# A 4096-node graph layer on one core: the first neighbour block's vector work in other slots, three masks in other places

## The chip, the cores and the metric

One core of one Trainium2 chip runs the whole kernel. The metric is the device time of one execution in microseconds. Engines are TensorE (PE in the profile; PEld is its weight load), VectorE (DVE), ScalarE (ACT), GpSimd (POOL) and SyncE (SP), each with an instruction queue of its own, ordered against the others only by semaphores.

## What is computed

Two layers over x (4096 x 512, f32) with a boolean adjacency matrix of 4096 x 4096. Layer 0 is masked attention with 8 heads; this case does not touch it. Layer 1, cut to what matters:

```python
h   = maximum(layernorm(x), 0)                 # x already holds x + attention
Ab  = adj > 0
keep = Ab & (cumsum(Ab, axis=1) <= 64)         # the first 64 neighbours of each row
cnt = keep.sum(axis=1)
nb_mean = (keep @ h) / maximum(cnt, 1)
xj  = leaky_relu(nb_mean @ W_nb.T + b_nb)
xi  = leaky_relu(h @ W_line.T + b_line)
out = x + xi + where(cnt > 0, xj, 0)
```

## The kernel before, in words

The kernel has four program blocks, one after the other, and all engines meet between two blocks: attention_inputs, attention, linear, neighbours. Masks are kept in DRAM (mask_scr, 32 blocks of 128 rows x 4096 keys, bf16; 0 where there is an edge, a large negative number where there is none). They are written there by the attention block with their columns in another order, so that a load takes four DMAs of 256 KB (mask_rows, L743).

**linear** (L769) works on the 32 row blocks as a software pipeline of 35 slots. In slot t, VectorE adds the attention to x (L874), takes the statistics of block t (L877, L880, L882), finishes the layer norm's factors of block t-1 (L310 to L318, L888), and for block u = t-3 makes y_lo (L893), adds the bias (L896), applies the leaky ReLU (L898) and adds into x1 (L901). ScalarE in slot t takes the square root of block t (L912), makes hn of block t-1 (L917), copies the transposed block t-2 out of PSUM (L923) and makes y_hi of block t-3 (L928). TensorE transposes block t-2 (L945) and makes 16 matmuls for block t-3 (L955): y = h W_nb, kept as y_hi + y_lo, and h W_line. SyncE loads x (L824) and the attention (L828) two slots ahead and stores x1 (L833) as acc_scr. The last three slots (32 to 34) only drain. mask_0, a tensor of this block alone, is loaded by SyncE (L858) before its last eight slots; ScalarE turns it into 0/1 edges in edge_0 in the three drain slots (L933, by edges, L763).

**neighbours** (L969) takes one row block per slot, 32 blocks. The order of its work for block u:

- GpSimd loads the mask of block t+2 into one of two mask buffers (the space of weights) once keep of block t is done (L1128, L1123). The masks of blocks 0 and 1 are loaded when the block starts (L1131).
- ScalarE makes the edges in four quarters (L1113). They stand between the copies of the block being multiplied: slot t runs edges(t) quarters 0 and 1, copied(t-2, 1), quarter 2, copied(t-2, 2), quarter 3, copied(t-2, 3), copied(t-1, 0). ScalarE takes them in this order whichever is ready. copied (L1097, L1102) turns a quarter of the transposed keep into f32r for TensorE, two buffers deep.
- VectorE (slot u+1) runs one running sum over 4096 columns (L1057), the total (L1060), the comparison with the mask in two halves (L1065), then the output of block u-2 (L1072 to L1081), then the counts (L1086 to L1090).
- SyncE transposes each half of keep by DMA into turned (L1030), stores the output (L1036) and loads acc (L1040).
- TensorE makes 64 matmuls a block, 16 for each quarter (L1144): keep times y_hi and y_lo.

Of the kernel before, what the change touches and what calls it, by code (L numbers as in the profile page):

```python
# [14 lines left out]
P = 128  # L15
N = 4096
# [730 lines left out]

def aggregate(nc, ctx, x, mask_scr, weights, biases, att_scr, acc_scr, out):

    y_hi = ctx.enter_context(nc.sbuf_tensor("y_hi", [P, NB, D], FR))  # L750
    y_lo = ctx.enter_context(nc.sbuf_tensor("y_lo", [P, NB, D], FR))
    edge_0 = ctx.enter_context(nc.sbuf_tensor("edge_0", [P, N], BF16))
    with ExitStack() as phase:
        linear(nc, phase, x, weights, biases[:, 1, :], att_scr, acc_scr, y_hi, y_lo, mask_scr, edge_0)
    with ExitStack() as phase:
        neighbours(nc, phase, mask_scr, weights, biases[:, 0, :], acc_scr, y_hi, y_lo, edge_0, out)
# [12 lines left out]
def linear(nc, ctx, x, weights, b_line, att_scr, acc_scr, y_hi, y_lo, mask_scr, edge_0):  # L769
# [6 lines left out]
    def sem(name):  # L776
# [5 lines left out]
    x1 = sb("x1", [P, R, D])  # L782
    att = sb("att", [P, A, H, DH])
# [5 lines left out]
    mask_0 = sb("mask_0", [P, N], BF16)  # L789
# [5 lines left out]
    s_id, s_m0, s_e0, s_x1, s_bn, s_ag, s_var, s_std, s_ln, s_scale, s_h, s_t, s_ht, s_yl, s_yhi, s_ylo, s_lb, s_lk, s_acc = (  # L795
        sem(k) for k in ("id", "m0", "e0", "x1", "bn", "ag", "var", "std", "ln", "scale", "h", "t", "ht", "yl", "yhi",
# [4 lines left out]
    s_st = [sem(f"st{b}") for b in range(R)]  # L801
    AHEAD = 2
# [14 lines left out]
    with nc.Block() as block:  # L817
        @block.sync
        def _(sp):
# [3 lines left out]
            def load_x(t, r):  # L823
                sp.dma_start(x1[:, r, :], x_rows[bass.ds(t, 1)].rearrange("o p c -> (o p) c"))\  # L824
                    .then_inc(s_xld[r], 16)
# [5 lines left out]
            def store(t, r):  # L831
                sp.wait_ge(s_acc, t + 1)
                sp.dma_start(acc_scr[bass.ds(t, 1)].rearrange("o p c -> (o p) c"), x1[:, r, :])\  # L833
                    .then_inc(s_st[r], 16)
# [22 lines left out]
            for r in range(TPB):  # L857
                sp.dma_start(mask_0[QT * r:QT * r + QT, :].rearrange("i (a c) -> i a c", c=TW),  # L858
                             mask_rows(mask_scr, 0)[r]).then_inc(s_m0, 16)
            for i in range(R):  # L860
                slot(NB // R - 1, i)
            for t in range(NB - LAST - 1, NB):
                store(t, t % R)
            for r in range(R):
                sp.wait_ge(s_st[r], 16 * (NB // R))

        @block.vector
        def _(dve):
            def slot(t, i):
                if has(t):  # L870
                    r, b = i % R, i % 2
                    dve.wait_ge(s_xld[r], 16 * ((t >> 3) + 1))
                    dve.wait_ge(s_ald[i % A], 16 * ((t >> 2) + 1))
                    dve.tensor_tensor(x1[:, r, :], x1[:, r, :], att[:, i % A].rearrange("p h d -> p (h d)"),  # L874
                                      ALU.add).then_inc(s_x1, 1)
                    dve.wait_ge(s_x1, t + 1)
                    dve.bn_stats(stats[:, b, :], x1[:, r, :]).then_inc(s_bn, 1)  # L877
# [12 lines left out]
                u, r, b = t - LAST, (i - LAST) % R, (i - LAST) % 2  # L890
                if has(u):
# [4 lines left out]
                    dve.tensor_tensor(lin[:, b, :], p_l[:, b, :], b_line, ALU.add).then_inc(s_lb, 1)  # L896
# [10 lines left out]
        def _(act):  # L907
            def slot(t, i):
# [5 lines left out]
                if has(u):  # L914
                    act.wait_ge(s_scale, u + 1)
                    ge(act, s_t, u - 1)
                    act.activation(hn[:, b, :], x1[:, r, :], ACT.Relu, bias=ln[:, b, 6:7],  # L917
# [49 lines left out]

def neighbours(nc, ctx, mask_scr, weights, b_nb, acc_scr, y_hi, y_lo, edge_0, out):  # L969
# [13 lines left out]
    turned = sb("turned", [P, NB, P], BF16)  # L983
    edge = [edge_0, sb("edge_1", [P, N], BF16)]
    keep = sb("keep", [P, 2, N], BF16)
    keep_t = sb("keep_t", [P, 2, G, P], FR)
    total = sb("total", [P, 2, 1])
    count = sb("count", [P, 2, 3])
# [27 lines left out]
    with nc.Block() as block:  # L1016
        @block.sync
        def _(sp):
            for i in range(2):
                sp.sem_inc(s_st[i], 16)  # L1020

            def slot(t, i, p):
                u = t - 1
                if has(u):
# [22 lines left out]
        def _(dve):  # L1047
            def slot(t, i, p):
                u, b = t - 1, 1 - i
                if has(u):  # L1050
                    if isinstance(u, int) and u == 0:
                        dve.wait_ge(s_mask[0], 16 * TPB)
# [10 lines left out]
                    for half in range(2):  # L1063
                        cols = slice(half * N // 2, (half + 1) * N // 2)
                        dve.tensor_tensor(keep[:, b, cols], keep[:, b, cols], mask[:, b, cols], ALU.is_le)\  # L1065
# [18 lines left out]
                if has(u):  # L1084
# [7 lines left out]
                    dve.wait_ge(s_ind2, u + 1)  # L1092
            slots(dve, slot)

        @block.scalar
        def _(act):
# [7 lines left out]
            def slot(t, i, p):  # L1104
                for g in range(NG):
                    if has(t - 2) and g > 0:
                        copied(t - 2, g)
                    if has(t) and not (isinstance(t, int) and t == 0):
                        if g == 0:
                            act.wait_ge(s_mask[i], 16 * TPB * (p + 1))  # L1110
                            ge(act, s_keep, 2 * t - 2)
                        for q in {0: (0, 1), 1: (2,), 2: (3,), 3: ()}[g]:
# [3 lines left out]
            act.sem_inc(s_edge, NG)  # L1116
# [3 lines left out]
        def _(pool):  # L1120
# [68 lines left out]
```

## Time and profile before

| what | value |
|---|---|
| median of 3 runs | 3145.18 us (3144.09 to 3147.35) |
| the profiled execution's own time | 3148.2 us |
| its span, first to last instruction | 3146.2 us |
| mean granted TensorE clock | 0.986 of full speed |
| attention and what is before it | up to about 2376 us of the span |
| linear block | about 2376 to 2640 us |
| neighbours block | about 2640 to 3146 us |

Times of a row are microseconds from the start of the span; a mean is in nanoseconds. The number in brackets is how long the engine had been idle before the instruction, and what ended that. "busy" of an engine says nothing of whether it sets the time; the idle entries and the chain do.

### The profile page before, as it was taken

What the parts mean: (1) busy time and instruction counts of PE and PEld (TensorE: products, weight loads), DVE (VectorE), ACT (ScalarE), POOL (GpSimd) and SP (SyncE); (2) the same over time, 40 slices, a digit from 0 to 9 for tenths busy, and PEclk for the clock granted to TensorE, in tenths of its full rate; (3) what the DMA queues carried; (4) which work ended last, traced back from release to release, by engine and by line L of the source; (5) the groups of instructions that cost most, each with busy time, mean ns of one, the idle gap of its engine ahead of it and who ended that gap; (6) DMA issues with size and microseconds to landing.
All of it is one profiled execution on the core that took longest, in us unless ns stands there. A gap on an engine that the chain in (4) does not pass through costs nothing. (4 is left out here: it accounts for less than half of the span.)

```text
span 3146.2 us, 88292 instructions
## 1 busy us (share of the span) xinstructions
PE 2978.3 (95%) x30464; PEld 1560.8 (50%) x30464; DVE 2832.0 (90%) x4696; ACT 1908.9 (61%) x3128; POOL 952.3 (30%) x4528
## 2 busy tenths in 40 slices
PE   3699999999999999999999999999997995999999
PEld 2243444444444444444444444444443442788887
DVE  5799999999999999999999999999995665899996
ACT  4465666667666676666666666677762222555553
POOL 1566533333333333333333333333330001111110
PEclk9899999999999999999999999999998997999999
DMA  9999954334333433433343344333323343888885
GB/s 269 234 223 219 210 188 160 134 137 165 136 133 134 159 133 127 164 134 133 133 160 132 134 146 147 133 133 133 133 91 93 101 118 85 162 182 183 176 184 121
DMA packets 361555, 477.63 MB, mean 152 GB/s; under 512 B 233552, under 2 KB 274512, under 8 KB 331600
## 3 DMA queue, kind: packets, MB, share of 16 engines
q1 hardware_dynamic: 280016, 389.61, 39.6%
q0 software_dynamic: 81280, 84.10, 14.4%
q8 instruction: 220, 3.60, 0.5%
q14 instruction: 39, 0.32, 0.0%
HBM read 406.32 MB, written 67.11 MB: 150 GB/s over the span
## 5 line engine op out<-in xcount | busy, mean ns | idle before, releaser
L533 ACT ACTIVATE pr<-pr,nmax 128x1024 f32<-128x1024 f32 x1024 | 1168.2, 1142 | 673.7 <-POOL nmax L653 673.7
L732 DVE CUSTOM_DVE_ANT_0 pr<-ps,mask 128x1024 f32<-128x1024 f32 x1024 | 1204.2, 1210 | 73.3 <-PE ps L391 65.8
L391 PE MATMUL ps<-k_st,q_st 64*32 64x512 f32 x16384 | 1011.2, 598 | 61.2 <-DVE cmax L732 40.3
L490 DVE STREAM_TRANSPOSE pr<-pr 128x768 f32<-128x768 f32 x1024 | 987.7, 965 | 1.4 <-ACT pr L533 1.4
L444 PE MATMUL po<-pr,v_st 128*64 128x256 f32 x6144 | 741.5, 383 | 2.3 <-DVE pr L490 2.3
L648 POOL COPY cmax<-cmax 32x2 f32<-32x2 f32 x1536 | 272.4, 177 | 1040.6 <-DVE cmax L732 988.2
L391 PEld LDWEIGHTS ps<-k_st,q_st 64*32 64x32 f32 x16384 | 247.9, 106 | 559.5 <-issue 559.0
L444 PEld LDWEIGHTS po<-pr,v_st 128*64 128x64 f32 x6144 | 408.1, 137 | 212.6 <-issue 43.5
L1144 PE MATMUL p_o<-y_hi,keep_t 128*128 128x512 f32 x1024 | 402.2, 393 | 36.3 <-ACT keep_t L1102 36.3
L1144 PE MATMUL p_o<-y_lo,keep_t 128*128 128x512 f32 x1024 | 401.6, 392 | 0.0
L653 POOL COPY nmax<-nmax 32x2 f32<-32x2 f32 x1536 | 276.4, 180 | 222.2 <-DVE nmax L493 180.3
L411 PEld LDWEIGHTS pt<-ident,pr 128*128 128x128 f32 x2048 | 219.2, 140 | 216.2 <-issue 213.3
L1057 DVE TENSOR_TENSOR_SCAN keep<-edge 128x4096 bf16<-128x4096 bf16 x32 | 278.1, 8691 | 41.4 <-ACT edge L766 15.9
L411 PE MATMUL pt<-ident,pr 128*128 128x128 f32 x2048 | 279.6, 279 | 2.1 <-ACT pr L533 1.7
L1102 ACT ACTIVATE keep_t<-turned 128x1024 fp32r<-128x1024 bf16 x128 | 136.0, 1063 | 212.9 <-PE p_o L1144 198.8
L1123 POOL DMA_DIRECT2D weights<-mask_scr x128 | 70.6, 552 | 642.1 <-DVE keep L1065 370.3
L540 ACT ACTIVATE pt_sb<-pt 128x1024 f32<-128x1024 f32 x256 | 256.4, 1002 | 1.8 <-PE pt L411 1.6
L444 PE MATMUL po<-pt_sb,v_st 128*64 128x256 f32 x2048 | 250.9, 386 | 3.1 <-issue 3.1
L1144 PEld LDWEIGHTS p_o<-y_hi,keep_t 128*128 128x128 f32 x1024 | 194.4, 190 | 78.6 <-ACT keep_t L1102 38.0
L955 PE MATMUL pl<-weights,ht 128*128 128x512 f32 x512 | 229.1, 601 | 0.0
L444 PEld LDWEIGHTS po<-pt_sb,v_st 128*64 128x64 f32 x2048 | 137.0, 137 | 165.7 <-issue 108.6
L1144 PEld LDWEIGHTS p_o<-y_lo,keep_t 128*128 128x128 f32 x1024 | 194.3, 190 | 40.5
(76 smaller groups left out, 1760.3 us busy)
## 6 DMA issues: line engine op xcount, KB each, us to landing
mask<-mask_scr SPq DMA_DIRECT2D x224, 1024.0 KB, 5.0
weights<-in_adj POOLq DMA_DIRECT2D x128, 256.0 KB, 10.8
mask_scr<-mask SPq DMA_DIRECT2D x64, 512.0 KB, 7.3
weights<-mask_scr POOLq DMA_DIRECT2D x128, 256.0 KB, 6.0
q_st<-q_scr SPq DMA_DIRECT2D x256, 64.0 KB, 4.5
q_scr<-qt SPq DMA_DIRECT2D x32, 256.0 KB, 3.9
k_st<-in_x2t POOLq DMA_DIRECT2D x16, 512.0 KB, 9.2
v_st<-in_v POOLq DMA_DIRECT2D x8, 1024.0 KB, 11.6
```

Of the source, the lines that this page charges most:

```text
L391: last = pe.matmul(ps[QT * r:QT * r + QT, m, half, :], q_st[dims, a, QT * j:QT * j + QT], c.k_st[e][dims, r, :], start=True, stop=True)
L411: last = pe.matmul(pt[:, m, y, :], pr[a][:, 2 * w - 2 + m, XW + y * P:XW + (y + 1) * P], c.ident[:, :], is_transpose=True, start=True, sto ...
L444: last = pe.matmul(po[half * DH:(half + 1) * DH, a, 0:ROWS], values[:, BK * w + x + half, :], moving, start=w == 0 and x == 0, stop=w == B ...
L490: dve.transpose(columns, columns).then_inc(s_xt, 1)
L533: act.activation(pr[a][:, j, :], pr[a][:, j, :], ACT.Exp, bias=nmax[:, (k - 1) % 2, m:m + 1], accum_out=rsum[:, a, 0, j:j + 1]).then_inc(s ...
L540: act.activation(pt_sb[:, a, 2 * w - 2:2 * w + 2, :, :], pt[:, :, :, :], ACT.Copy).then_inc(s_pt, 2)
L648: last = pool.tensor_copy(cmax[0:QT, k % 2, r, :], cmax[QT * r:QT * r + QT, k % 2, 0, :])
L653: last = pool.tensor_copy(nmax[QT * r:QT * r + QT, k % 2, :], nmax[0:QT, k % 2, :])
L732: return dve.tensor_tensor_reduce(out=out, in0=scores, in1=mask, scale=1.0, scalar=LOWEST, op0=ALU.add, op1=ALU.max, accum_out=top)
L955: last = pe.matmul(dst[:, b, :], ht[:, b, k, :], weights[:, n, k, :], start=k == 0, stop=k == KB - 1)
L1057: dve.tensor_tensor_scan(keep[:, b, :], edge[b][:, :], edge[b][:, :], -float(KEEP), ALU.add, ALU.min).then_inc(s_seen, 1)
L1144: last = pe.matmul(p_o[:, i, :], keep_t[:, g % 2, m, :], y[:, G * g + m, :], start=(g == 0 and m == 0 and s == 0), stop=(g == NG - 1 and m ...
```

## The change

A class Shared holds tensors that both blocks of layer 1 use. In linear, block 0 of the neighbours is finished up to its transposed keep:

- ScalarE makes edge_0's quarters in slots 25 to 28 (E0 = 25), no longer in the drain slots.
- VectorE makes block 0's running sum in four quarters in slots 26 to 29, in place in edge_0, each starting from the last column of the quarter before (copied to `part`), ahead of y_lo. In slots 30 and 31 it makes the two halves of the comparison and, in slot 30, the total and the counts.
- SyncE transposes the two halves of edge_0 into turned, between its last loop slot and the last four stores.
- mask_0 lies in turned, mask_1 in keep's first buffer; both are loaded by SyncE before the last eight slots (8 DMAs where there were 4). ScalarE makes edge_1 from mask_1 in slots 33 and 34, after the stores of x1's first four buffers, which now lie in edge_1's space. att lies in keep's second buffer.
- GpSimd loads mask_2 into weights after TensorE's last matmul (s_yl at 32) and waits for it before the block ends.
- lin has one buffer in place of two, act_l is gone (the leaky ReLU is made in place), with a wait on s_acc before L896.
- The last eight slots are written out, where they were the loop's last pass.

In neighbours, the slots for block 0 have no sum, comparison or transpose; block 1 compares with mask_1 in keep; edges of blocks 0 and 1 are left out; GpSimd loads mask 3 at once and mask 4 after keep of block 2.

```diff
+        self.edge_0 = sb("edge_0", [P, N], BF16)
+        self.turned = sb("turned", [P, NB, P], BF16)
+        self.keep = sb("keep", [P, 2, N], BF16)
+        self.mask_0 = self.turned[:, :, :].rearrange("p b n -> p (b n)")
+        self.mask_1 = self.keep[:, 0, :]
+        self.att = self.keep[:, 1, :].bitcast(F32).rearrange("p (a h d) -> p a h d", h=H, d=DH)
+        self.edge_1 = sb("edge_1", [P, N], BF16)
+        self.rows = self.edge_1[:, :].bitcast(F32).rearrange("p (r c) -> p r c", c=D)
...
-    x1 = sb("x1", [P, R, D])
-    att = sb("att", [P, A, H, DH])
+    y_hi, y_lo, att = shared.y_hi, shared.y_lo, shared.att
+    more_rows = sb("more_rows", [P, R // 2, D])
+    x1 = [(shared.rows, more_rows)[r // (R // 2)][:, r % (R // 2), :] for r in range(R)]
+    edge_0, edge_1, mask_0, mask_1 = shared.edge_0, shared.edge_1, shared.mask_0, shared.mask_1
+    total, count = shared.total, shared.count
...
-    lin = sb("lin", [P, 2, D])
-    act_l = sb("act_l", [P, 2, D])
+    lin = sb("lin", [P, D])
+    part = sb("part", [P, EDGES])
...
+    E0 = NB - R + 1
+    SCAN = E0 + 1
+    KEPT = SCAN + EDGES
...
-        with eng.Fori(1, NB // R) as p:
+        with eng.Fori(1, NB // R - 1) as p:
             for i in range(R):
                 slot(R * p + i, i)
+        for i in range(R):
+            slot(NB - R + i, i)
...
+            for r in range(TPB):
+                sp.dma_start(mask_1[QT * r:QT * r + QT, :].rearrange("i (a c) -> i a c", c=TW),
+                             mask_rows(mask_scr, 1)[r]).then_inc(s_m1, 16)
...
+            for half in range(2):
+                sp.wait_ge(s_keep, half + 1)
+                sp.dma_start_transpose(shared.turned[:, half * NB // 2:(half + 1) * NB // 2, :],
+                                       edge_0[:, half * N // 2:(half + 1) * N // 2]).then_inc(s_turned[half], 16)
...
+            def block_0_scan(q):
+                cols = slice(q * EW, (q + 1) * EW)
+                dve.wait_ge(s_e0, q + 1)
+                counted = -float(KEEP)
+                if q > 0:
+                    dve.wait_ge(s_seen, q)
+                    dve.tensor_copy(part[:, q:q + 1], edge_0[:, q * EW - 1:q * EW]).then_inc(s_part, 1)
+                    dve.wait_ge(s_part, q)
+                    counted = part[:, q:q + 1]
+                dve.tensor_tensor_scan(edge_0[:, cols], edge_0[:, cols], edge_0[:, cols], counted, ALU.add, ALU.min)\
+                    .then_inc(s_seen, 1)
+            def block_0_kept(half):
+                if half == 0:
+                    dve.wait_ge(s_seen, EDGES)
+                    dve.tensor_scalar(total[:, 0, :], edge_0[:, N - 1:N], float(KEEP), None, ALU.add).then_inc(s_tot, 1)
+                    dve.wait_ge(s_tot, 1)
+                cols = slice(half * N // 2, (half + 1) * N // 2)
+                dve.tensor_tensor(edge_0[:, cols], edge_0[:, cols], mask_0[:, cols], ALU.is_le).then_inc(s_keep, 1)
+                if half == 0:
+                    dve.tensor_scalar(count[:, 0, 0:1], total[:, 0, :], float(KEEP), 1.0, ALU.min, ALU.max)\
+                        .then_inc(s_cnt, 1)
+                    dve.tensor_copy(count[:, 0, 2:3], total[:, 0, :]).then_inc(s_ind, 1)
+                    dve.wait_ge(s_cnt, 1)
+                    dve.reciprocal(count[:, 0, 1:2], count[:, 0, 0:1]).then_inc(s_rc, 1)
...
+                if isinstance(t, int) and SCAN <= t < KEPT:
+                    block_0_scan(t - SCAN)
+                if isinstance(t, int) and KEPT <= t < KEPT + 2:
+                    block_0_kept(t - KEPT)
...
+                    ge(dve, s_acc, u)
+                    dve.tensor_tensor(lin[:, :], p_l[:, b, :], b_line, ALU.add).then_inc(s_lb, 1)
                     dve.wait_ge(s_lb, u + 2)
-                    dve.scalar_tensor_tensor(act_l[:, b, :], lin[:, b, :], 0.01, lin[:, b, :],
+                    dve.scalar_tensor_tensor(lin[:, :], lin[:, :], 0.01, lin[:, :],
                                              ALU.mult, ALU.max).then_inc(s_lk, 1)
                     dve.wait_ge(s_lk, u + 1)
-                    dve.tensor_tensor(x1[:, r, :], x1[:, r, :], act_l[:, b, :], ALU.add).then_inc(s_acc, 1)
+                    dve.tensor_tensor(x1[r], x1[r], lin[:, :], ALU.add).then_inc(s_acc, 1)
...
-                if not has(t):
-                    if t == NB:
-                        act.wait_ge(s_m0, 16 * TPB)
-                    for g in range(EDGES * (t - NB) // LAST, EDGES * (t - NB + 1) // LAST):
-                        edges(act, edge_0, mask_0, g).then_inc(s_e0, 1)
+                if isinstance(t, int) and E0 <= t < E0 + EDGES:
+                    act.wait_ge(s_m0, 16 * TPB)
+                    edges(act, edge_0, mask_0, t - E0).then_inc(s_e0, 1)
+                if isinstance(t, int) and t > NB:
+                    if t == NB + 1:
+                        act.wait_ge(s_m1, 16 * TPB)
+                        for k in range(R // 2):
+                            act.wait_ge(s_st[k], 16 * (NB // R))
+                    for g in range(2 * (t - NB - 1), 2 * (t - NB)):
+                        edges(act, edge_1, mask_1, g).then_inc(s_e1, 1)
...
+            mask_2 = weights[:, :, :, :].bitcast(BF16).rearrange("p b k c -> p b (k c)")[:, 0, :]
+            pool.wait_ge(s_yl, NB)
+            for r in range(TPB):
+                pool.dma_start(mask_2[QT * r:QT * r + QT, :].rearrange("i (a c) -> i a c", c=TW),
+                               mask_rows(mask_scr, 2)[r]).then_inc(s_m2, 16)
+            pool.wait_ge(s_m2, 16 * TPB)
...
+                if has(u) and not (isinstance(u, int) and u == 0):
...
+                later = has(u) and not (isinstance(u, int) and u == 0)
+                if later:
+                    limit = shared.mask_1 if isinstance(u, int) and u == 1 else mask[:, b, :]
...
+                    if has(t) and not (isinstance(t, int) and t < 2):
+                        order = ((0, 1), (2,), (3,), ())
+                        if order[g] and order[g][0] == 0:
+                            if i == 1:
+                                act.wait_ge(s_mask[i], 16 * TPB * p)
+                            elif not isinstance(t, int) or t > 2:
+                                act.wait_ge(s_mask[i], 16 * TPB * (p - 1))
                             ge(act, s_keep, 2 * t - 2)
-                        for q in {0: (0, 1), 1: (2,), 2: (3,), 3: ()}[g]:
+                        for q in order[g]:
...
-            act.sem_inc(s_edge, NG)
+            act.sem_inc(s_edge, 2 * NG)
...
-                    pool.wait_ge(s_keep, 2 * t + 2)
-                    passed(pool, s_pool_passed)
-                    load(t + 2, i)
-            for t in range(2):
-                load(t, t)
+                    if not isinstance(t, int) or t > 1:
+                        pool.wait_ge(s_keep, 2 * t + 2)
+                        passed(pool, s_pool_passed)
+                    if not isinstance(t, int) or t > 0:
+                        load(t + 2, i)
```

## Rows read from the trace of the kernel before

**Rows 1.** The profile page: busy time and share of each engine.

```profile
PE 2978.3 (95%) x30464; PEld 1560.8 (50%) x30464; DVE 2832.0 (90%) x4696; ACT 1908.9 (61%) x3128; POOL 952.3 (30%) x4528
```

**Rows 2.** The chain that ended last: start, length, what.

```profile
2642.34 6.03 DMA weights<-mask_scr
...
2674.74 14.01 PE p_o L1144 x48
...
2689.92 14.68 DMA turned<-keep
...
2705.73 435.55 PE p_o L1144 x1920
```

**Rows 3.** TensorE's timeline: matmuls behind its idle times in neighbours.

```profile
2664.38 0.79 PE L1144 MATMUL p_o<-y_hi,keep_t 128*128 128x512 f32 x1 [30.20 <-ACT keep_t L1102]
...
2674.74 0.80 PE L1144 MATMUL p_o<-y_hi,keep_t 128*128 128x512 f32 x1 [3.59 <-ACT keep_t L1102]
...
2705.73 0.50 PE L1144 MATMUL p_o<-y_hi,keep_t 128*128 128x512 f32 x1 [2.49 <-ACT keep_t L1102]
```

**Rows 4.** Stretches: us, busy time of each engine, granted clock, DMA share, GB/s.

```profile
2500.00:2600.00 100.00, 99.75 (x264) 44.27 (x263) 68.12 (x184) 25.81 (x52) 0.00 (x0) 1.00 0.41 113
...
2660.00:2672.00 12.00, 6.78 (x16) 4.98 (x16) 11.44 (x7) 1.31 (x2) 2.32 (x5) 0.56 1.05 165
...
2705.00:2720.00 15.00, 14.27 (x63) 11.79 (x64) 11.44 (x9) 10.49 (x11) 2.18 (x4) 1.00 0.97 220
```

**Rows 5.** VectorE's timeline in slot 26 of linear: last factor, then y_lo.

```profile
2573.29 0.16 DVE L888 SCALAR_TENSOR_TENSOR ln<-mv,ln 128x1 f32<-128x1 f32 x1
...
2575.43 0.69 DVE L893 TENSOR_TENSOR y_lo<-pl,y_hi 128x512 f32 x1 [1.98 <-ACT y_hi L928]
```

**Rows 6.** The weight loads' timeline, the same slot: the next block's transposes.

```profile
2574.35 0.42 PEld L945 LDWEIGHTS pl<-ident,hn 128*128 128x128 f32 x4 [0.83 <-ACT hn L917]
```

**Rows 7.** Groups of instructions by line: busy us, mean ns, idle before.

```profile
L1057 DVE TENSOR_TENSOR_SCAN keep<-edge 128x4096 bf16<-128x4096 bf16 x32 | 278.1, 8691 | 41.4 <-ACT edge L766 15.9 <-DMA turned<-keep 14.7 <-DMA weights<-mask_scr 10.8
...
L1065 DVE TENSOR_TENSOR keep<-keep,weights 128x2048 bf16<-128x2048 bf16 x64 | 75.6, 1221 | 1.1
...
L1060 DVE TENSOR_SCALAR total<-keep 128x1 f32<-128x1 bf16 x32 | 4.9, 153 | 1.1
```

**Rows 8.** SyncE's queue in linear: the four mask_0 loads, and the last store.

```profile
2549.29 1.83 SPq L858 DMA_DIRECT2D mask<-mask_scr  x4
...
2637.61 0.33 SPq L833 DMA_DIRECT2D acc_scr<-x  x1
```

**Rows 9.** GpSimd's first mask loads; all of them: issue ns, landing us.

```profile
2640.68 4.39 POOL L1123 DMA_DIRECT2D weights<-mask_scr  x8 [264.43 <-POOLq L817]
...
L1123 POOL DMA_DIRECT2D weights<-mask_scr x128: 550/552/583, 2640.7 to 3088.3; - x128
...
DMA to landing us min/median/max: 4.1/6.0/13.6
```

**Rows 10.** SyncE's transposes of block 0; ScalarE's copy behind them.

```profile
2658.70 8.16 SPq L1030 DMA_TRANSPOSE turned<-keep  x2
...
2663.27 1.06 ACT L1102 ACTIVATE keep_t<-turned 128x1024 fp32r<-128x1024 bf16 x1 [6.40 <-DMA turned<-keep]
```

**Rows 11.** A block in step (4): comparison, mask load, copies and edges, next sums.

```profile
2720.85 2.36 DVE L1065 TENSOR_TENSOR keep<-keep,weights 128x2048 bf16<-128x2048 bf16 x2
...
2723.99 2.39 POOL L1123 DMA_DIRECT2D weights<-mask_scr  x4 [15.25 <-DVE keep L1065]
...
2731.49 1.06 ACT L1102 ACTIVATE keep_t<-turned 128x1024 fp32r<-128x1024 bf16 x1 [2.56 <-PE p_o L1144]
...
2732.68 2.00 ACT L766 ACTIVATE edge<-weights 128x1024 bf16<-128x1024 bf16 x2
...
2735.12 1.07 ACT L1102 ACTIVATE keep_t<-turned 128x1024 fp32r<-128x1024 bf16 x1 [0.43 <-PE p_o L1144]
...
2740.95 8.69 DVE L1057 TENSOR_TENSOR_SCAN keep<-edge 128x4096 bf16<-128x4096 bf16 x1 [0.66 <-ACT edge L766]
```

More of the change, by code:

```diff
@@ L745, in mask_rows, with __init__, sb @@
     return mask_scr[bass.ds(t, 1)].rearrange("o (a i) (j c) -> j (o i) a c", a=RANGES, c=TW)
+class Shared:
+    def __init__(self, nc, ctx):
+        def sb(name, shape, dt):
+            return ctx.enter_context(nc.sbuf_tensor(name, shape, dt))
+        self.y_hi = sb("y_hi", [P, NB, D], FR)
+        self.y_lo = sb("y_lo", [P, NB, D], FR)
+        self.edge_0 = sb("edge_0", [P, N], BF16)
[6 more added lines that the diff above has]
+        self.rows = self.edge_1[:, :].bitcast(F32).rearrange("p (r c) -> p r c", c=D)
+        self.total = sb("total", [P, 2, 1], F32)
+        self.count = sb("count", [P, 2, 3], F32)
 def aggregate(nc, ctx, x, mask_scr, weights, biases, att_scr, acc_scr, out):
-    y_hi = ctx.enter_context(nc.sbuf_tensor("y_hi", [P, NB, D], FR))
-    y_lo = ctx.enter_context(nc.sbuf_tensor("y_lo", [P, NB, D], FR))
-    edge_0 = ctx.enter_context(nc.sbuf_tensor("edge_0", [P, N], BF16))
+    shared = Shared(nc, ctx)
     with ExitStack() as phase:
-        linear(nc, phase, x, weights, biases[:, 1, :], att_scr, acc_scr, y_hi, y_lo, mask_scr, edge_0)
+        linear(nc, phase, shared, x, weights, biases[:, 1, :], att_scr, acc_scr, mask_scr)
     with ExitStack() as phase:
-        neighbours(nc, phase, mask_scr, weights, biases[:, 0, :], acc_scr, y_hi, y_lo, edge_0, out)
+        neighbours(nc, phase, shared, mask_scr, weights, biases[:, 0, :], acc_scr, out)
 EDGES = 4
@@ L766, in edges, with linear @@
     return act.activation(dst[:, cols], mask[:, cols], ACT.Copy, scale=-1.0 / NEG_STORED, bias=1.0)
-def linear(nc, ctx, x, weights, b_line, att_scr, acc_scr, y_hi, y_lo, mask_scr, edge_0):
+def linear(nc, ctx, shared, x, weights, b_line, att_scr, acc_scr, mask_scr):
     def sb(name, shape, dt=F32):
@@ L801, in linear @@
     s_st = [sem(f"st{b}") for b in range(R)]
+    s_turned = [sem(f"turned{half}") for half in range(2)]
     AHEAD = 2
     LAST = 3
+    E0 = NB - R + 1
+    SCAN = E0 + 1
+    KEPT = SCAN + EDGES
     def slots(eng, slot):
@@ L865, in _ @@
                 sp.wait_ge(s_st[r], 16 * (NB // R))
+            for half in range(2):
+                sp.wait_ge(s_turned[half], 16)
         @block.vector
         def _(dve):
+            def block_0_scan(q):
[22 more added lines that the diff above has]
+                    dve.reciprocal(count[:, 0, 1:2], count[:, 0, 0:1]).then_inc(s_rc, 1)
             def slot(t, i):
@@ L873, in slot @@
                     dve.wait_ge(s_ald[i % A], 16 * ((t >> 2) + 1))
-                    dve.tensor_tensor(x1[:, r, :], x1[:, r, :], att[:, i % A].rearrange("p h d -> p (h d)"),
+                    dve.tensor_tensor(x1[r], x1[r], att[:, i % A].rearrange("p h d -> p (h d)"),
                                       ALU.add).then_inc(s_x1, 1)
                     dve.wait_ge(s_x1, t + 1)
-                    dve.bn_stats(stats[:, b, :], x1[:, r, :]).then_inc(s_bn, 1)
+                    dve.bn_stats(stats[:, b, :], x1[r]).then_inc(s_bn, 1)
                     dve.wait_ge(s_bn, t + 1)
@@ L966, in _, with neighbours @@
                                base=0, pattern=[[-1, P]], channel_multiplier=1).then_inc(s_id, 1)
-def neighbours(nc, ctx, mask_scr, weights, b_nb, acc_scr, y_hi, y_lo, edge_0, out):
+            mask_2 = weights[:, :, :, :].bitcast(BF16).rearrange("p b k c -> p b (k c)")[:, 0, :]
[4 more added lines that the diff above has]
+            pool.wait_ge(s_m2, 16 * TPB)
+def neighbours(nc, ctx, shared, mask_scr, weights, b_nb, acc_scr, out):
     def sb(name, shape, dt=F32):
@@ L982, in neighbours @@
     mask = weights[:, :, :, :].bitcast(BF16).rearrange("p b k c -> p b (k c)")
-    turned = sb("turned", [P, NB, P], BF16)
-    edge = [edge_0, sb("edge_1", [P, N], BF16)]
-    keep = sb("keep", [P, 2, N], BF16)
+    y_hi, y_lo, turned, keep = shared.y_hi, shared.y_lo, shared.turned, shared.keep
     keep_t = sb("keep_t", [P, 2, G, P], FR)
-    total = sb("total", [P, 2, 1])
-    count = sb("count", [P, 2, 3])
+    edge = [shared.edge_0, shared.edge_1]
+    total, count = shared.total, shared.count
     some = sb("some", [P, 2, 1])
@@ L1020, in _ @@
                 sp.sem_inc(s_st[i], 16)
+            for half in range(2):
+                sp.sem_inc(s_turned[half], 16)
             def slot(t, i, p):
                 u = t - 1
-                if has(u):
+                if has(u) and not (isinstance(u, int) and u == 0):
                     for half in range(2):
@@ L1064, in slot @@
                         cols = slice(half * N // 2, (half + 1) * N // 2)
-                        dve.tensor_tensor(keep[:, b, cols], keep[:, b, cols], mask[:, b, cols], ALU.is_le)\
+                        dve.tensor_tensor(keep[:, b, cols], keep[:, b, cols], limit[:, cols], ALU.is_le)\
                             .then_inc(s_keep, 1)
@@ L1083, in slot @@
                 u = t - 1
-                if has(u):
+                if later:
                     dve.wait_ge(s_tot, u + 1)
@@ L1092, in slot @@
                     dve.wait_ge(s_ind2, u + 1)
+            for s in (s_seen, s_tot, s_cnt, s_ind2, s_rc):
+                dve.sem_inc(s, 1)
+            dve.sem_inc(s_keep, 2)
             slots(dve, slot)
```

18 lines of the change are left out of this document (5 added, 13 removed).

## The prediction

> **What bounds the kernel now.** Read the page first: TensorE is busy 95% of the span [rows 1]. A busy share doesn't say where time is lost, so the chain of waits comes next. From 2705.73 us to the end it is one unbroken run of 1920 matmuls, 435.55 us, 0.2269 us each [rows 2]. All 2048 matmuls of the neighbours block at that pace take 464.6 us. Nothing in those last 30 blocks can be gained by moving vector work, since every other engine already fits under TensorE there. What can be gained lies ahead of 2705.73: the chain passes through a mask load, block 0's running sum, comparison and transpose, and then through one DMA transpose of 14.68 us [rows 2].
>
> TensorE's timeline shows what that costs [rows 3]: 30.20 us idle until 2664.38, then 3.59 us, then 2.49 us. Its last matmul of linear thus ended at 2634.18. Two stretches at the low clock level (1.2 GHz) come on top: the granted clock is 0.56 in 2660 to 2672 us [rows 4], and the chain's piece of 48 matmuls behind the second gap took 14.01 us where 48 x 0.2269 is 10.9, so one slow start costs 3.1 us [rows 2]. Check: from the first matmul to the end of the last it is 2705.73 + 435.55 - 2664.38 = 476.9 us; less 464.6 that leaves 12.3, and 3.59 + 2.49 + 2 x 3.1 is 12.3. So everything above the floor is accounted for.
>
> **The linear slots: what is put in.** A slot is 7.6 us (264 matmul records in 100 us, 20 a slot) and TensorE is busy 99.75 us of 100 [rows 4], yet it isn't free-running: its transposes wait for hn each slot, 0.83 us against the usual 0.24 or so [rows 6]. VectorE's own slot has one gap: 1.98 us between the last factor, done at 2573.45, and y_lo, which waits for y_hi at 2575.43 [rows 5]. y_hi stands on ScalarE behind hn, and hn waits for that same factor, so VectorE's 5.6 us of work plus this 1.98 us is the loop that sets 7.6. The new work stands exactly in the gap.
> - Running sum: 8691 ns for 4096 columns [rows 7], so 2.17 us a quarter, 0.2 us over the gap. Three of the four carry a one-column copy ahead with its semaphore, for which I take the 0.15 us of the one-column total [rows 7] and 0.04 for the wait: 0.4 over. Sum 0.2 + 3 x 0.4 = 1.4; neighbouring instructions overlap a little, so I take 1.3 us. Bounds: 0, if TensorE's slack swallowed it, and 4 x 2.3 + 3.1 for the comparisons = 12.3, if the gap hid nothing. The row of the gap stands at the very place, so the low value.
> - Comparison: 1.22 us a half [rows 7], with four one-column operations of 0.15 in slot 30: 1.9 us, under 1.98. Nothing, with that gap as its cover; without it 3.1 us, as above.
> - ScalarE's quarters in slots 25 to 28, some 1.0 us each (two took 2.00 [rows 11]): ScalarE is busy 25.81 us of 100 there [rows 4]. Nothing. Its two quarters in each of slots 33 and 34 take the place of the old ones; their wait is for x1 stores of block 27, eight slots after the masks.
> - SyncE: four more mask issues, 1.83 us for four [rows 8], so the eight run from 2549.3 to 2553.0. Queued behind them are the next store (a slot of 7.6 us after the last, so about 2555) and loads two slots ahead. Nothing.
> - Two transposes on SyncE between slot 31 and the last four stores: they occupied the queue for 8.16 us together [rows 10]. Behind them stand the stores of blocks 28 to 31; only the last one (issued at 2637.61 [rows 8]) matters, and it comes over 15 us later. Nothing. One buffer for lin: its wait is for VectorE's own step a slot earlier. Nothing.
>
> **The end of linear: a wait is added.** GpSimd now loads mask 2 after TensorE's last matmul and holds the block open. TensorE ends at 2634.2 + 1.3 = 2635.5. GpSimd's first DMA comes about 0.7 us after what it waits for (0.78 in rows 11, from the comparison's end at 2723.21 to 2723.99), the fourth starts 1.65 later (three of 0.55 [rows 9]): 2637.85. Landing: 4.1 us is the shortest of all mask loads, 6.0 the median [rows 9], 6.03 the one at this place with four more DMAs behind it [rows 2]; the longest is 13.6 [rows 9] and stays as the far end (+8 us). I take 5.5, nearest to the row of this place: 2643.35. The last store, out at 2637.61 + 1.3 and landed some 2 us later, is covered by this; without GpSimd's wait the block would end about 2.4 us sooner. What waits for it is everything.
>
> The Trainium skill has a rule against this spot (SBUF — State Buffer, "A bandwidth-pool intuition that's wrong"): while VectorE holds the shared port pair in a 2-port mode, GpSimd can't write the descriptors of its DMAs, which wait until VectorE ends. It is taken up among the rivals; here the row decides: 128 issues, most of them beside VectorE's work, took 550 to 583 ns [rows 9].
>
> **The start of neighbours.** Block 0 is already transposed. ScalarE's first copy follows the meeting of the engines by some 0.3 us (my estimate from GpSimd's 0.7), and a copy to the first matmul takes 1.11 us (2663.27 to 2664.38 [rows 10, 3]). First matmul: 2643.35 + 0.3 + 1.11 = 2644.8, instead of 2664.38: **19.6 us sooner**. TensorE has then been idle 9.3 us, more than the 3.59 that cost it the clock, so one slow start of 3.1 stays.
>
> Then: does VectorE keep ahead? Block 0 lasts 64 x 0.2269 + 3.1 = 17.6, so TensorE reaches block 1 at 2662.4 and block 2 at 2676.9. VectorE starts block 1's sum at once, its edges being ready: 2643.6 + 8.7 + 0.2 + 2.4 = 2654.9. Lead 7.5 us; the transpose needs 4.6 (2658.70 to 2663.27 [rows 10]) and the copy 1.1, from the first half on. Enough. Block 2: mask 2 is there, edges are done by 2654, the sum runs 2655.4 to 2664.1, comparison done at 2666.7; lead 10.2. Here the tightest loop is the mask of block 4: issued 0.8 after the comparison, landed within 8.7 (2723.99 to 2732.68), two edge quarters 2.0, then the copy of the second quarter 1.1 [rows 11], which TensorE needs 3.6 us into its block: a lead of 9.0 is needed, 10.2 is there (in the settled blocks: 2723.2 against about 2734.8, 11.6). VectorE's period is 14.5 less its 0.66 idle [rows 11], so the lead grows from there. I allow 0.5 us for stalls. So 3.59 and 2.49 go, and one slow start: 3.59 + 2.49 + 3.1 - 0.5 = **8.7 us**.
>
> **Sum.** -19.6 - 8.7 = -28.3 us; the 1.3 of linear is inside the first term. The profiled execution took 3148.2 us, 2.0 more than its span, and would come to 3119.9; the median of the runs is 3145.18, 3.0 below it, which gives 3116.9. Forecast **3117 us**. The idle time that stays is the end of linear: 9.3 us on the mask 2 load and the first copy, which is late next.
>
> **Rivals.**
> - *Opening stalls come back.* Mask 4, the transposes of block 2 and the loads of acc fall together as before, where a transpose took 14.68 us [rows 2]. For it: the lead is 1.2 us over the need, and DMA share in the settled stretch is high (0.97 [rows 4]). Against: transpose and load are apart by the pattern of the settled blocks, where the copy waits for TensorE, not for the DMA [rows 11]. Price: up to a gap of 3.6, one slow start 3.1 and 1 to 2 more, about 8: 3125 us. Chance 0.13.
> - *The gap in the linear slots hides nothing*, as ScalarE's order or semaphores spend it otherwise: 12.3 in place of 1.3: 3128 us. Against: rows 5. Chance 0.06.
> - *Mask 2's descriptors wait for VectorE.* If GpSimd's four issues began only when VectorE's last add is done (2637.6 + 1.3, when the last store is issued [rows 8]) instead of at 2636.2, the block would end 2.7 us later: 3119.6. The skill's page above names the lock; the same page ("Who interferes with whom") says tensor_tensor has no 2-port mode, and VectorE runs two-input operations there. Chance 0.04.
> - *Slower: TensorE loses its clock inside linear.* Place: slots 26 to 34. A pause of 2.49 us left the clock at 1.00 (2705 to 2720 [rows 4]), one of 3.59 lost it [rows 3, 2]. If the sum comes wholly on top, the pause is some 0.6 + 2.4 = 3.0 us, between the two. At half the clock a slot costs up to 7.6 us more. It decides from four such slots on (30 us against 28.3 gained); six make 45.6 - 28.3 = +17, 3162 us. Against: the sum overlaps the present wait nearly whole. Chance 0.03.
> - *It brings nothing* because work moved forward only lets TensorE wait for VectorE's second block. Against: mask 1 and its edges are moved too. About 3143 us, chance 0.02.
>
> **Numbers.** The forecast's case has 0.72: its bounds are 4.1 and 6.0 us for the landing (-1.4, +0.5; at 13.6 it would be 3125), 0 for the slots (-1.3), 0 to 3 for stalls, and 1.5 us either way for what the meeting of engines costs and the spread of runs (3.3 us before). That makes 3112 to 3122. The range reaches on to the first and third rival: 3110 to 3127. What a measurement can tell from no change is about 0.2%, 6.3 us. Faster by more: all cases but the last two, 0.95; within: 0.02; slower: 0.03.
>
> **What would show it.** In the profile after: VectorE's y_lo in slots 26 to 29 starts 0.2 to 0.5 us later than 7.6 us after the last one, and waits for its own sum, not for y_hi; TensorE's idle time before its first L1144-type matmul is 9 to 10 us with GpSimd's mask 2 DMA ahead of it in the chain; the clock is low once, for some 6 us; no idle of over 1 us follows. Wrong would be: an idle time over 12 us there, a second slow stretch, a mask load or a transpose as releaser of ScalarE's copies in blocks 1 to 4, or granted clock under 1.00 between 2500 and 2630 us.

## The result and the profile after

| | before | after |
|---|---|---|
| median | 3145.18 us (5 runs, 3141.13 to 3148.52) | 3131.68 us (5 runs, 3127.05 to 3132.91) |
| profiled execution, its span | 3148.2, 3146.2 us | 3132.28, 3130.6 us |

The ratio is 0.995 (95% interval 0.9936 to 0.9964): 13.5 us faster, where 28 were forecast; 3131.7 lies above the range of 3110 to 3127. The chain that ended last after the change:

```profile
2643.95 1.06 ACT keep_t L1193
2645.01 0.04 issue
2645.06 480.52 PE p_o L1240 x2048
```

All 2048 matmuls of the neighbours block now run without a gap, from 2645.06 us; [rows 3] had three idle times there. The first matmul is where the forecast put it (2644.8). But the run is 480.52 us long, where the forecast had 464.6 and 3.1 for the slow start. The windows show the slow start (granted clock 0.74) and then settled blocks at the full granted clock (columns as in rows 4):

```profile
2640.00:2660.00 20.00, 14.94 (x54) 11.92 (x55) 15.50 (x8) 8.79 (x9) 2.17 (x4) 0.74 0.60 133
...
2700.00:2800.00 100.00, 100.00 (x430) 80.27 (x429) 92.49 (x72) 54.29 (x54) 13.22 (x24) 1.00 0.83 177
```

430 matmuls in 100 us are 0.2326 us each (from the starts of the matmuls, averaged over the settled blocks, 0.2333 here and 0.2267 in the kernel before, whose whole run in rows 2 gives 0.2269). Engine busy shares say nothing of it: TensorE is "100% busy" at either pace.

Is it the traffic of the other engines? The last stretch of each kernel answers that: the last copy is made, no other engine works and no DMA moves. Two windows, before and then after, and behind them the 26th matmul from the end and the last one of each:

```profile
3135.50:3141.00 5.50, 5.50 (x26) 4.45 (x24) 0.00 (x0) 0.00 (x0) 0.00 (x0) 1.00 0.00 0
...
3119.50:3125.00 5.50, 5.50 (x25) 4.40 (x25) 0.00 (x0) 0.00 (x0) 0.00 (x0) 1.00 0.00 0
```

```profile
3135.21 0.39 PE L1144 MATMUL p_o<-y_hi,keep_t 128*128 128x512 f32 x1
...
3140.88 0.39 PE L1144 MATMUL p_o<-y_lo,keep_t 128*128 128x512 f32 x1
...
3119.34 0.40 PE L1240 MATMUL p_o<-y_hi,keep_t 128*128 128x512 f32 x1
...
3125.17 0.40 PE L1240 MATMUL p_o<-y_lo,keep_t 128*128 128x512 f32 x1
```

25 steps take 5.67 us before and 5.83 after, 0.227 and 0.233 each. So the slower pace needs nobody but TensorE.

VectorE's slots 25 to 27 and 30, to hold against [rows 5]:

```profile
2567.16 0.69 DVE L966 TENSOR_TENSOR y_lo<-pl,y_hi 128x512 fp32r<-128x512 f32 x1 [1.85 <-ACT y_hi L1002]
...
2572.71 2.28 DVE L920 TENSOR_TENSOR_SCAN edge<-edge 128x1024 bf16<-128x1024 bf16 x1
2574.91 0.67 DVE L966 TENSOR_TENSOR y_lo<-pl,y_hi 128x512 fp32r<-128x512 f32 x1
...
2580.43 0.15 DVE L917 CAST part<-edge 128x1 f32<-128x1 bf16 x1
2580.62 2.35 DVE L920 TENSOR_TENSOR_SCAN edge<-edge,part 128x1024 bf16<-128x1024 bf16 x1
2582.89 0.67 DVE L966 TENSOR_TENSOR y_lo<-pl,y_hi 128x512 fp32r<-128x512 f32 x1
...
2606.28 0.69 DVE L966 TENSOR_TENSOR y_lo<-pl,y_hi 128x512 fp32r<-128x512 f32 x1 [0.26 <-ACT y_hi L1002]
```

The sums fill the gap and y_lo no longer waits for y_hi; the slots are 7.75 and 7.98 us. Those written out without new work are 7.48 where the loop's were 7.6, which pays for part of it. The comparison hides as forecast (0.26 us of the gap are left in slot 30).

The end of linear, by the queues' timelines (GpSimd's mask 2, then mask 4; SyncE's eight mask loads, two transposes, the last four stores), TensorE's first matmul, and the times to landing: first those of mask 2's four DMAs, then those of two DMAs alone, the first load of acc (2.7) and the last store (5.1):

```profile
2634.90 2.21 POOL L1050 DMA_DIRECT2D weights<-mask_scr  x4 [258.99 <-PE pl L1034]
...
2667.85 2.18 POOL L1219 DMA_DIRECT2D weights<-mask_scr  x4 [21.43 <-DVE keep L1152]
```

```profile
2549.04 1.83 SPq L889 DMA_DIRECT2D turned<-mask_scr  x4
2550.92 2.14 SPq L892 DMA_DIRECT2D keep<-mask_scr  x4
...
2609.44 5.33 SPq L898 DMA_TRANSPOSE turned<-edge  x2
2616.52 21.84 SPq L864 DMA_DIRECT2D acc_scr<-more_rows  x4
```

```profile
2645.06 0.79 PE L1240 MATMUL p_o<-y_hi,keep_t 128*128 128x512 f32 x1 [10.46 <-ACT keep_t L1193]
```

```profile
DMA to landing us min/median/max: 4.4/5.2/6.1
...
DMA to landing us min/median/max: 2.7/3.9/5.1
```

TensorE ended linear at 2634.60 and idled 10.46 us (forecast 9.3). The four mask 2 issues took 2.21 us beside VectorE's last four steps: no waiting for VectorE. Mask 2's fourth DMA, issued at 2636.56, landed 6.1 us later, at about 2642.6; the last store, issued at 2638.03, landed at about 2643.1. So the store came last, and the block ended on it.

### The profile page after: what moved, and what is told of

Read it like the earlier page. It is cut to its first block and busy times, and to the rows that moved or that the text cites. A ratio compares the mean times of both kernels' runs of the same rounds, so it can differ in the third digit from the quotient of the medians.

```text
span 3130.6 us, 88217 instructions
## 1 busy us (share of the span) xinstructions
PE 2992.9 (96%) x30464; PEld 1560.7 (50%) x30464; DVE 2829.8 (90%) x4702; ACT 1905.7 (61%) x3128; POOL 940.3 (30%) x4520
## 5 line engine op out<-in xcount | busy, mean ns | idle before, releaser
L1144 DVE TENSOR_TENSOR_SCAN keep<-edge 128x4096 bf16<-128x4096 bf16 x31 | 269.4, 8692 | 35.6 <-ACT edge L788 27.8
L533 ACT ACTIVATION_READ_ACCUMULATOR pr<-pr,nmax 128x1 f32 x1024 | 191.1, 187 | 0.0
```

Source lines behind the costliest of these rows:

```text
L533: act.activation(pr[a][:, j, :], pr[a][:, j, :], ACT.Exp, bias=nmax[:, (k - 1) % 2, m:m + 1], accum_out=rsum[:, a, 0, j:j + 1]).then_inc(s ...
L1144: dve.tensor_tensor_scan(keep[:, b, :], edge[b][:, :], edge[b][:, :], -float(KEEP), ALU.add, ALU.min).then_inc(s_seen, 1)
```

## The experiments

**Undo the shift, and make it alone.**

```diff
+    sb("pad", [P, 48])
     keep_t = sb("keep_t", [P, 2, G, P], FR)
```

> The changed kernel with 192 unused bytes a partition ahead of keep_t; nothing else is changed. In the kernel before, keep_t begins 128 bytes past a multiple of 256; in the changed kernel, where total and count lie ahead of it, 192 past one (64 bytes further); here 128 past one again. Theory A (the place of keep_t in its partition sets the pace of the matmuls that load it as weights): the pace goes back from 0.2346 us a matmul over all 2048 (0.2332 in settled blocks) to 0.227, so 2048 matmuls from the first to the last end take about 468 us in place of 480.5, and the time is about 3119 us in this run, 12 to 13 below the changed kernel. Rival B (something else in the changed kernel slows TensorE: the order of ScalarE's work, the other places of keep, edge_1 and turned, code written out): the pace stays 0.233 and the time about 3132. Rival C (that chip or that moment was slower): this kernel and the changed one are both near 3119 here, with the ratio of this run to before at 0.9915 in either case; C is told from A by the next run.

Measured: 3116.9 us (3113.96 to 3119.33), ratio 0.9909 (0.9896 to 0.9923).

```profile
2643.41 467.07 PE p_o L1241 x2048
```

The second run puts `sb("pad", [P, 16])` at the same line of the kernel before.

> The kernel before with 64 unused bytes a partition ahead of keep_t, so that keep_t begins where it does in the changed kernel; the small tensors behind it move too. Theory A: the settled pace goes from 0.2268 to 0.233 us a matmul and the time up by about 13 us to some 3158 (ratio 1.004). Rivals B and C: no difference, 3145 us.

Measured: 3159.32 us, ratio 1.0041 (1.0026 to 1.0056). Its chain, to hold against the last of rows 2:

```profile
2706.47 448.28 PE p_o L1145 x1920
```

64 unused bytes cost 12.7 us over 1920 matmuls in a kernel that has nothing else of the change; 192 give them back in the changed one. The cause is shown both ways, and rivals B and C are out.

**The place of the weights, or their distance from y?** Here the same 64 bytes stand ahead of y_hi in the kernel before, so keep_t has the address of the slow kernels and the distance of the fast one.

> The kernel before with 64 unused bytes ahead of y_hi, so that y_hi, y_lo and keep_t all move by 64 bytes and stand to each other as they did. Theory A in its form 'the place of the weights alone': pace 0.233, as in the run before. Theory A in its form 'the place of the weights relative to the moving rows y': pace 0.2268. If the pace is above 0.233, the place of y counts for itself as well.

The pace is the fast one, so the distance counts, not the address:

```profile
2800.00:2900.00 100.00, 100.00 (x443) 82.81 (x442) 93.92 (x77) 56.45 (x56) 15.42 (x28) 1.00 0.86 183
```

Its single time was 3152.01, longer because of the opening: the last unbroken run began at 2721.75 only, behind one more late transpose (14.88 us) and a gap of 4.17. Three runs with keep_t split into two tensors (`keep_t[g % 2]`, pads between) looked for the rule.

> The kernel before with keep_t as two tensors, the second (odd quarters) 32 bytes further up than it was. Theory A: even quarters keep 16 matmuls in 3.63 us; odd quarters differ: 3.68 if the cost grows with the distance from a multiple of 128 (half of 64's 0.10), 3.73 or more if any place off a multiple of 64 or 128 costs the same. Rivals B and C: both 3.63.

Measured: the copies follow each other by 3.73 and 3.64 us in turn, 436 matmuls in 100 us (its single time was 3152.63). 32 bytes cost nearly the same as 64.

> The kernel before, with y_hi and y_lo 64 bytes further up, and keep_t as two tensors: the first (even quarters) begins 128 bytes past a multiple of 256 as in the kernel before, and so 64 past a multiple of 128 counted from y; the second (odd quarters) begins 128 past a multiple of 256 counted from y. Theory A1 (only the distance between the weights and the moving rows counts, and modulo 128 bytes): even quarters 3.73 us for 16 matmuls, odd ones 3.63. Theory A2 (the distance counts modulo 256 or more): both 3.73. Theory A3 (the place of keep_t alone, and the fast pace of the run with all moved by 64 was chance): even 3.63.

> The kernel before with keep_t as two tensors: counted from the start of y_hi (modulo the 2048 bytes of one of its rows) the first (even quarters) begins at 128, the second (odd quarters) at 192. So far: 0 and 256 give 3.63 us for 16 matmuls, 32 and 64 give 3.73, and the pair 192 and 384 gave 3.72 for one and 3.65 to 3.67 on the mean for the other. Theory A1 (only the distance modulo 128 counts): even 3.63, odd 3.73. Theory A2 (modulo 256): 3.73 for both. A value between, as for 384, would say that neither is the whole rule.

Both gave some 433 matmuls in 100 us. Which buffer is which can be told by counting matmuls from the first one, 16 to a quarter. The first matmuls of quarters 0, 1 and 2 of block 25, in the kernel with 192 and 384:

```profile
3045.28 0.39 PE L1148 MATMUL p_o<-y_hi,keep_t 128*128 128x512 f32 x1
...
3048.94 0.40 PE L1148 MATMUL p_o<-y_hi,keep_t 128*128 128x512 f32 x1
...
3052.67 0.39 PE L1148 MATMUL p_o<-y_hi,keep_t 128*128 128x512 f32 x1
```

Quarter 0 (192) took 3.66 us, quarter 1 (384) 3.73. Averaged over the settled blocks a matmul took 0.2304 us from the buffer at 192, in both kernels, and 0.2326 from those at 384 and at 128; in the kernel before it, 0.2330 at 32. So distances of 0 and 256 go at 0.2267; 192 loses 0.0037 us a matmul; 32, 64, 128 and 384 lose 0.0059 to 0.0066. A1 is refuted: 128 and 384 are multiples of 128 and slow. A2 fails in that 192 pays only about half. That 0 goes as 256 and 128 as 384 fits a distance that counts modulo 256, but the whole rule, and what in the chip makes it, are open. Nor was y moved by itself against keep_t and the tensors between; that the distance from y counts, and not from one of those, rests on the last stretch above, where TensorE alone reads. Both kernels' single times (3156.05 and 3162.58) hold opening stalls as well.

**The end of linear.** The next kernels are the padded one with one more edit. First: GpSimd does not hold the block open.

```diff
-            pool.wait_ge(s_m2, 16 * TPB)
...
+                            else:
+                                act.wait_ge(shared.s_m2, 16 * TPB)
```

> The padded changed kernel (192 bytes ahead of keep_t), with one more edit: GpSimd still loads mask 2 behind TensorE's last matmul of linear, but doesn't hold the block open for it; ScalarE waits for it, ahead of block 2's edges. Theory of the prediction (the block's end is set by mask 2's landing, the last x1 store is some 2 us ahead of it): TensorE's idle time before its first matmul of neighbours falls from 10.3 us to about 8.4, nothing is added later, and the time is about 1.9 us below the padded kernel (ratio to before near 0.990). Rival (the end is set by the last store, or by what the meeting of the engines costs): still 10.3 us.

Measured: 3118.24 us, ratio 0.9919 (0.9905 to 0.9932): no gain, idle 10.55. The rival's first form holds:

```profile
2646.47 0.80 PE L1243 MATMUL p_o<-y_hi,keep_t 128*128 128x512 f32 x1 [10.55 <-ACT keep_t L1194]
```

```profile
DMA to landing us min/median/max: 2.7/3.9/5.2
```

The last store, issued at 2639.36 while mask 2 was in transfer, took 5.2 us to land, where such stores took 2.0 (median) in the kernel before. It landed at about 2644.6, and mask 2's fourth DMA half a microsecond earlier: the store ended the block, as in the changed kernel, so there was nothing to gain by not waiting for the mask. So the store was to go first: SyncE issues mask 2 behind it.

> The padded kernel without GpSimd's mask 2 load: SyncE issues it behind the last store of x1, and only ScalarE waits for it, ahead of block 2's edges. In the run where GpSimd loaded it and nobody held the block open, the last store took 5.2 us to land in place of 2.0 and the block ended as late as before. Theory (mask 2's transfer ahead of the last store delays the store, and the block ends when the later of the two lands): TensorE's idle time before neighbours falls from 10.3 to about 7.3 us; mask 2 lands some 2 us after that, edges and ScalarE's second copy follow, so TensorE pauses about 1 us behind its first 16 matmuls; in all about 2 us below the padded kernel (ratio to before 0.990). Rival (the meeting of the engines itself costs the 10 us): idle stays at 10.

```profile
2640.71 0.80 PE L1243 MATMUL p_o<-y_hi,keep_t 128*128 128x512 f32 x1 [7.76 <-ACT keep_t L1194]
...
2648.03 0.50 PE L1243 MATMUL p_o<-y_hi,keep_t 128*128 128x512 f32 x1 [1.49 <-ACT keep_t L1194]
```

Idle 7.76 and a pause of 1.49, as forecast to half a microsecond. The time, 3115.89 (ratio 0.9908, 0.9893 to 0.9922), can't be told from the padded kernel's 0.9909; the 1 to 2 us show in the trace alone. Is the early load of mask 2 needed?

> The padded changed kernel, but mask 2 is loaded by GpSimd at the start of neighbours, ahead of mask 3, as the first masks were in the kernel before. Theory (mask 2 has to be there because its edges stand on ScalarE ahead of block 0's second copy): first matmul about 1.9 us sooner, then a gap behind the first 16 matmuls of about 3.7 us and a second slow start of 3.1 us: in all some 5 us slower than the padded kernel, 3122 us. Rival (the early load brings nothing): 1.9 us faster than the padded kernel.

```profile
2638.31 0.80 PE L1231 MATMUL p_o<-y_hi,keep_t 128*128 128x512 f32 x1 [7.34 <-ACT keep_t L1188]
...
2649.38 0.79 PE L1231 MATMUL p_o<-y_hi,keep_t 128*128 128x512 f32 x1 [5.39 <-ACT keep_t L1188]
```

It is: the first matmul comes 3 us sooner, and then ScalarE's second copy waits behind block 2's edges for the mask. 3125.19 us, ratio 0.9941 (0.9926 to 0.9957), against 0.9909. The trace is of an execution of 3118.33 us, 6.9 less than the median, so these rows show only part of what the other executions paid.

**The slow start.** This kernel adds to the one without the wait:

```diff
+            for _ in range(15):
+                pe.matmul(p_t[:, 0, :], ht[:, 0, 0, :], y_hi[:, 0, :].bitcast(F32), start=True, stop=True)
```

> The kernel of the first run of this call, and TensorE makes 15 more matmuls (into a free PSUM buffer, read by nobody) behind its last one of linear, 6.4 us at 0.43 each, so that its idle time is about 2 us where it was about 8.4. In the kernel before, an idle time of 2.49 us left the granted clock at the high level and one of 3.59 did not. Theory: the slow start of 3.1 us is gone, matmuls go at 0.227 us from the first on, and the time is 3.1 us below the first run's. Rival (the slow start comes from something else than the pause, as cold buffers or the first copies): no gain.

The clock stayed up over the meeting of the engines (first matmul 0.50 us, granted clock 1.00), so the slow start does come from the pause; but the time is 3129.86, ratio 0.995 (0.9937 to 0.9964): 11.6 us slower than without it. The first reason is the size of the edit. In f32 the 15 matmuls are 30 in the trace and took 13.04 us, not 6.4 (TensorE; then SyncE's last store and its first load of neighbours):

```profile
2631.67 13.04 PE L1041 MATMUL pl<-y_hi,ht 128*128 128x512 f32 x30
```

```profile
2635.27 0.33 SPq L865 DMA_DIRECT2D acc_scr<-more_rows  x1
...
2645.23 0.34 SPq L1130 DMA_DIRECT2D acc<-acc_scr  x1
```

The last store landed 5.1 us after its issue, at 2640.4. In the changed kernel the load of acc followed such a landing by 0.9 us, here by 4.8: TensorE itself held the block open, for some 3.9 us. The rest was lost behind it. (The shares are rough: in this trace TensorE ended linear 4.1 us earlier than in the trace without the edit.) TensorE's idle times, then three stretches:

```profile
2646.24 0.50 PE L1245 MATMUL p_o<-y_hi,keep_t 128*128 128x512 f32 x1 [1.53 <-ACT keep_t L1196]
...
2661.41 0.50 PE L1245 MATMUL p_o<-y_hi,keep_t 128*128 128x512 f32 x1 [0.36 <-ACT keep_t L1196]
...
2682.88 0.50 PE L1245 MATMUL p_o<-y_hi,keep_t 128*128 128x512 f32 x1 [3.00 <-ACT keep_t L1196]
...
2716.58 0.79 PE L1245 MATMUL p_o<-y_hi,keep_t 128*128 128x512 f32 x1 [6.41 <-ACT keep_t L1196]
```

```profile
2640.00:2650.00 10.00, 8.47 (x27) 4.84 (x27) 4.44 (x1) 4.85 (x5) 2.17 (x4) 1.00 0.36 87
...
2683.00:2686.00 3.00, 3.00 (x9) 2.36 (x10) 2.25 (x8) 2.67 (x3) 2.17 (x4) 0.66 0.66 119
...
2716.00:2724.00 8.00, 7.42 (x23) 5.89 (x24) 0.00 (x0) 5.49 (x7) 0.18 (x1) 0.66 1.11 251
```

The first block runs at full clock, so TensorE reaches block 2 at 2661.41 + 14.5 = 2675.9, 7.5 us after its comparison (done at 2668.43). The prediction's working asked for 9.0, with 8.7 from the first issue of a mask load to its landing; here that took 10.8 (2669.04 to 2679.88), which makes some 11. The mask of block 4 was the late one, then a transpose fell beside a mask load, as this kernel's ScalarE and chain show:

```profile
2679.88 2.00 ACT L789 ACTIVATE edge<-weights 128x1024 bf16<-128x1024 bf16 x2 [5.89 <-DMA weights<-mask_scr]
```

```profile
2698.82 16.55 DMA turned<-keep
```

In the changed kernel the slow start hands VectorE about 3 us of lead, and the same wait is 1.71 us, which TensorE does not feel:

```profile
2676.70 2.00 ACT L788 ACTIVATE edge<-weights 128x1024 bf16<-128x1024 bf16 x2 [1.71 <-DMA weights<-mask_scr]
```

**The linear loop.** The padded kernel with a second sum in slots 26 to 29.

> The padded kernel with one more running sum of 1024 columns in each of slots 26 to 29, written over lin before lin is needed; its result is used by nobody. Theory (VectorE's slot is the loop that sets the pace of linear, and its gap of 1.98 us is used up by the first sum): each of the four slots becomes 2.3 us longer, the first matmul of neighbours comes 9.2 us later, and the time is 3126 us. Rival 'TensorE loses its clock in linear': its pause is then about 3.3 us a slot; if the clock falls, slots cost up to 7.6 us more each and the time is above 3145. Rival 'TensorE has slack': less than 9 us.

Measured: 3129.29 us, ratio 0.9946 (0.9928 to 0.9963), by the ratios 11.6 us over the padded kernel; y_lo follows y_lo by 10.44 us, 2.46 more than with one sum, 9.8 in four slots; the other 2 us lie within the intervals.

```profile
2589.25 0.69 DVE L974 TENSOR_TENSOR y_lo<-pl,y_hi 128x512 fp32r<-128x512 f32 x1
...
2599.69 0.69 DVE L974 TENSOR_TENSOR y_lo<-pl,y_hi 128x512 fp32r<-128x512 f32 x1
```

```profile
2550.00:2600.00 50.00, 46.28 (x119) 20.45 (x119) 41.38 (x88) 15.70 (x28) 0.00 (x0) 0.97 0.52 134
```

VectorE's slot is the loop, and what stands in it beyond the gap counts in full. The granted clock dipped (0.97 here, 0.94 in 2600 to 2630 us), but four longer slots did not make it fall for good; the slower rival would have needed more.

## Why the prediction was wrong

- **The failed step is the first one**: "All 2048 matmuls of the neighbours block at that pace take 464.6 us. Nothing in those last 30 blocks can be gained by moving vector work", and so, unsaid, nothing lost. The change moves no work there, but it moves keep_t by 64 bytes against y. That costs 480.5 - 467.1 = 13.4 us between the changed and the padded kernel, with 2048 x 0.0066 = 13.5 expected from the settled paces, 0.2333 and 0.2267. The diff showed it: total and count, 8 and 24 bytes, had gone ahead of keep_t. The prediction costed each moved instruction and none of the moved tensors.
- Without that shift the forecast of 3117 stands against 3116.9 measured. That it fits to a tenth is luck: the profiled execution was forecast at 3119.9 and took 3117.15, and the 3.0 us taken off to come to the median were 0.25 there.
- Linear slots: 1.3 us forecast; TensorE's last matmul ended 0.4 us later than before. Against the loop's slots of 7.6 the four with a sum cost 1.2 together, so the 1.3 was rightly priced (0.50, 0.50, 0.48 and 0.27 over the written-out slots' 7.48); that the written-out slots are 0.13 shorter the working didn't have. Why they are was not tested.
- End of linear: 2643.35 forecast, as the landing of mask 2. Mask 2 had landed at 2642.6 and the store, forecast for some 2640.9, at 2643.1. The size was right, the reason was not: "The last store, out at 2637.61 + 1.3 and landed some 2 us later, is covered by this" missed that beside mask 2's transfer that store takes 5.1 us. "Without GpSimd's wait the block would end about 2.4 us sooner" is refuted by the run without the wait.
- The rival by which mask 2's descriptors wait for VectorE did not happen: four issues in 2.21 us beside VectorE, so the tensor_tensor reading of the Trainium skill's page (SBUF — State Buffer, "Who interferes with whom") agrees with the trace.
- Opening: no idle time over 1 us where 0.5 in all was allowed. The kernel that had a lead of 7.5 us stalled, which agrees with a needed lead of 9.0, though its mask load was 2.1 us slower as well.
- The slow start: 3.1 us forecast, 467.07 - 464.6 = 2.5 in the padded kernel.
- The signs: y_lo in slots 26 to 29 came 0.15 to 0.4 us later than 7.6 after the last one, the idle time was 10.46 where 9 to 10 stood, and the clock was low once. One sign named as wrong did appear: a transpose released ScalarE's first copy of block 1 (2.86 us of waiting, until 2659.12). TensorE did not wait for it.
- The comparison, the edges, eight mask issues (out by 2553.1), both transposes (5.33 us on the queue): free, as said.

## What to carry to other kernels

When a diff changes what is allocated, or in which order, work out where the operands of the matmuls on the path come to stand, before and after; a pad of a few bytes is a run worth making whenever a settled pace moves while clock and order stay. Price a change of an opening by the lead that each later stage has over TensorE: removing a stall, or even a slow start, spends that lead. A wait taken off a block's end gives nothing while the transfer that it waited for still slows the store beside it.

## What the runs showed of the hardware

- The pace of matmuls at full clock depends on how far the weights' tensor begins from the rows that stream past them (counted modulo the 2048 bytes of a row): 0.2267 us a matmul at 0 and 256, 0.2304 at 192, 0.2326 at 128 and 384, 0.2330 at 32, 0.2333 at 64, and no less so while every other engine and the DMA queues rest. The Trainium skill (TensorE: Matmul & The Clock Gate, "Step-by-step: what each phase is for") has the two operands read through two independent ports; in these runs the pace depends on how the two operands stand to each other, so the two reads are not independent in time, and the measurement decides.
- A store of 256 KB took 2.0 us alone and 5.1 to 5.2 beside a mask load of 1 MB; a DMA transpose took 4.6 in [rows 10] and 16.55 beside a mask load.
- After 2.49 us of idle time the granted clock stayed at 1.00 (rows 3 and 4). After 3.00 us (ahead of 2682.88) the first matmul still took 0.50 us, but the clock fell a microsecond later: it was 0.66 in 2683 to 2686 us. After 6.41 us the first matmul took 0.79 and the granted clock of the next 8 us was 0.66.
